# Squares for the query and key norm on ScalarE out of PSUM, and new weights in a kernel's ready-list

## What was changed

The square of each chunk moves from GpSimd, which read the bf16 copy, to ScalarE, which reads the PSUM bank itself with the function Square. A bank is now free when the square is done, not when the copy is. In the scheduler's model the durations of several operations and the urgency numbers are replaced. One wait is added ahead of a VectorE operation of the layer norm (`lsV`), for earlier VectorE work.

```diff
-                ops["qk", b, t, c] = ("PE", 1.72, [])
+                ops["qk", b, t, c] = ("PE", 1.95, [])
                 ops["qkA", b, t, c] = ("ACT", 0.6, [("qk", b, t, c)] + ([("rope2", b - 1, t)] if b else []))
-                ops["sq", b, t, c] = ("POOL", 1.08, [("qkA", b, t, c)])
+                ops["sq", b, t, c] = ("ACT", 0.62, [("qkA", b, t, c)])
...
-            ops["rope1", b, t] = ("DVE", 2.45, [("nrm", b, t), ("tbl", b)])
+            ops["rope1", b, t] = ("DVE", 3.8, [("nrm", b, t), ("tbl", b)])
...
-            ops["rope2", b, t] = ("DVE", 2.45, [("rope1", b, t), ("ropeP", b, t)])
+            ops["rope2", b, t] = ("DVE", 2.8, [("rope1", b, t), ("ropeP", b, t)])
...
-        ops["sc", n] = ("PE", 0.00084 * (cols + 128 * item_mask(n)[2]), new_w + ([("ex", n - 2)] if n > 1 else []))
-        ops["ex", n] = ("ACT", 1.08, [("sc", n)] + ([("av", n - 3)] if n > 2 else []))
+        ops["sc", n] = ("PE", 0.00055 * cols + 0.2 + 0.08 * item_mask(n)[2], new_w + ([("ex", n - 2)] if n > 1 else []))
+        ops["ex", n] = ("ACT", 1.11, [("sc", n)] + ([("av", n - 3)] if n > 2 else []))
...
-        ops["av", n] = ("PE", 0.00084 * cols, [("ex", n)] + new_p)
+        ops["av", n] = ("PE", 0.00105 * cols + 0.05, [("ex", n)] + new_p)
...
-    unit_end = {"qk": "qkA", "nrm": "nrmA", "bc": "bcV", "v": "vV", "wo": "woV", "lst": "lsV"}
+    unit_end = {"qk": "sq", "nrm": "nrmA", "bc": "bcV", "v": "vV", "wo": "woV", "lst": "lsV"}
...
-    for u, kinds in ((0, ("nmV", "sq", "tbl", "rot", "lst", "lsA", "lsV", "vV")), (0.5, ("nmA",)),
-                     (1, ("sc", "nrmV", "lq", "lqd")), (1.5, ("lap",)),
-                     (2, ("ex", "bc", "bcV", "ropeP", "qkA")), (3, ("nrm", "nrmA", "rope1")), (4, ("av", "woV")),
-                     (5, ("rope2", "lqP", "lax")), (7.5, ("lapP",))):
+    for u, kinds in ((-0.2, ("sq",)),
+                     (0, ("nmV", "tbl", "rot", "lst", "vV",)),
+                     (0.2, ("lsA",)),
+                     (0.3, ("nrmA",)),
+                     (0.5, ("nmA",)),
+                     (1, ("nrmV", "lq", "lqd",)),
+                     (1.5, ("lap",)),
+                     (2, ("bcV", "ropeP", "qkA", "rope1",)),
+                     (2.4, ("bc",)),
+                     (2.5, ("av",)),
+                     (2.9, ("lsV",)),
+                     (3, ("nrm",)),
+                     (4.3, ("woV",)),
+                     (5, ("rope2", "lqP", "lax",)),
+                     (6.5, ("ex", "sc",)),
+                     (7.5, ("lapP",))):
...
-            bank_free.append(("rw_a", 32, k[1] * 8 + k[2] * 4 + k[3] + 1))
+            bank_free.append(("sq_a", 32, k[1] * 8 + k[2] * 4 + k[3] + 1))
...
-                    e.wait_ge(S("sq_g"), 32 * l + 8 * b + 4 * t + 4)
+                    e.wait_ge(S("sq_a"), 32 * l + 8 * b + 4 * t + 4)
...
+                    if i:
+                        e.wait_ge(S("ld_v"), 4 * i)
...
+                elif kind == "sq":
+                    b, t, c = ev[1:]
+                    u = use[("qk", b, t, c)]
+                    e.wait_ge(S("fb_pe"), FB * l + u + 1)
+                    o = c * T + b * 512
+                    e.activation(out=qkf[t][:, o:o + 512], in_=P3[:, (u % 2) * 512:(u % 2) * 512 + 512],
+                                 func=AF.Square).then_inc(S("sq_a"), 1)
...
-                if kind == "sq":
-                    b, t, c = ev[1:]
-                    e.wait_ge(S("rw_a"), 32 * l + 8 * b + 4 * t + c + 1)
-                    r = raw[t][:, c * 512:(c + 1) * 512]
-                    e.tensor_tensor(out=qkf[t][:, c * T + b * 512:c * T + b * 512 + 512], in0=r, in1=r,
-                                    op=ALU.mult).then_inc(S("sq_g"), 1)
-                elif kind == "ropeP":
+                if kind == "ropeP":
```

More of the change, by code:

```diff
@@ L472, in build_program @@
             for c in range(4):
-                ops["qk", b, t, c] = ("PE", 1.72, [])
+                ops["qk", b, t, c] = ("PE", 1.95, [])
                 ops["qkA", b, t, c] = ("ACT", 0.6, [("qk", b, t, c)] + ([("rope2", b - 1, t)] if b else []))
-                ops["sq", b, t, c] = ("POOL", 1.08, [("qkA", b, t, c)])
+                ops["sq", b, t, c] = ("ACT", 0.62, [("qkA", b, t, c)])
                 ops["bc", b, t, c] = ("PE", 0.22, [("nrmA", b, t), ("rope2", b, t)])
                 ops["bcV", b, t, c] = ("DVE", 0.7, [("bc", b, t, c)])
-            ops["nrm", b, t] = ("PE", 0.87, [("sq", b, t, 3)])
+            ops["nrm", b, t] = ("PE", 0.5, [("sq", b, t, 3)])
             ops["nrmV", b, t] = ("DVE", 0.7, [("nrm", b, t)])
@@ L481, in build_program @@
             ops["rot", b, t] = ("SP", 3.0, [("qkA", b, t, 3)] + prev)
-            ops["rope1", b, t] = ("DVE", 2.45, [("nrm", b, t), ("tbl", b)])
+            ops["rope1", b, t] = ("DVE", 3.8, [("nrm", b, t), ("tbl", b)])
             ops["ropeP", b, t] = ("POOL", 4.4, [("rot", b, t), ("tbl", b)])
-            ops["rope2", b, t] = ("DVE", 2.45, [("rope1", b, t), ("ropeP", b, t)])
+            ops["rope2", b, t] = ("DVE", 2.8, [("rope1", b, t), ("ropeP", b, t)])
         for i in range(4):
-            ops["v", b, i] = ("PE", 1.72, [])
+            ops["v", b, i] = ("PE", 1.95, [])
             ops["vV", b, i] = ("DVE", 0.7, [("v", b, i)] + ([("av", pair_last[7])] if b == 3 else []))
         for m in range(8):
-            ops["wo", b, m] = ("PE", 0.87, [("nmV", 4 * b + 3)])
+            ops["wo", b, m] = ("PE", 1.0, [("nmV", 4 * b + 3)])
             ops["woV", b, m] = ("DVE", 0.7, [("wo", b, m)])
@@ L507, in build_program @@
             if q:
-                ops["lqd", b, q] = ("DVE", 2.2 if q == 3 else 1.4,
+                ops["lqd", b, q] = ("DVE", (2.5, 1.25, 1.95)[q - 1],
                                     [("lq", b, q)] + ([("lst", b - 1, 1)] if b and q == 1 else []))
@@ L511, in build_program @@
             ops["lapP", b, q] = ("POOL", 2.5, [("lsA", b), ("lap", b, q)])
-            ops["lax", b, q] = ("ACT", 1.3, [("lapP", b, q)])
+            ops["lax", b, q] = ("ACT", 1.6, [("lapP", b, q)])
         ops["lst", b, 0] = ("PE", 1.0, [("lqP", b)])
@@ L517, in build_program @@
         ops["lsA", b] = ("ACT", 1.35, [("lsV", b, 1)])
-    unit_end = {"qk": "qkA", "nrm": "nrmA", "bc": "bcV", "v": "vV", "wo": "woV", "lst": "lsV"}
-    unit_of = {end: k for k, end in unit_end.items() if end not in ("qkA", "nrmA")}
+    unit_end = {"qk": "sq", "nrm": "nrmA", "bc": "bcV", "v": "vV", "wo": "woV", "lst": "lsV"}
+    unit_of = {end: k for k, end in unit_end.items() if end not in ("sq", "nrmA")}
     unit_of["nrmV"] = "nrm"
     urgent = {}
-    for u, kinds in ((0, ("nmV", "sq", "tbl", "rot", "lst", "lsA", "lsV", "vV")), (0.5, ("nmA",)),
-                     (1, ("sc", "nrmV", "lq", "lqd")), (1.5, ("lap",)),
-                     (2, ("ex", "bc", "bcV", "ropeP", "qkA")), (3, ("nrm", "nrmA", "rope1")), (4, ("av", "woV")),
-                     (5, ("rope2", "lqP", "lax")), (7.5, ("lapP",))):
+    for u, kinds in ((-0.2, ("sq",)),
[14 more added lines that the diff above has]
+                     (7.5, ("lapP",))):
         for k in kinds:
             urgent[k] = u
-    for i, (k, b) in enumerate((("v", 0), ("qk", 2), ("qk", 0), ("v", 2), ("qk", 1), ("v", 1), ("wo", 0),
-                                ("qk", 3), ("v", 3), ("wo", 1), ("wo", 2), ("wo", 3))):
-        urgent[k, b] = 3.1 + 0.4 * i if i < 2 else 6 + 0.1 * i
+    for k, b, u in (("v", 0, 3.1), ("qk", 2, 3.5), ("qk", 0, 6.2), ("v", 2, 6.3), ("qk", 1, 6.4), ("v", 1, 6.5), ("wo", 0, 6.6), ("qk", 3, 6.7), ("v", 3, 6.8), ("wo", 1, 6.9), ("wo", 2, 7), ("wo", 3, 7.1)):
+        urgent[k, b] = u
     order = ready_order(ops, urgent, lambda k: (unit_end[k[0]],) + k[1:], unit_end, 2, {})
```

## The program it belongs to

```python
# x: (8, 2048, 1024); xn = layernorm(x)
s = mla(xn)                      # latent attention, 16 heads, causal
h = xn
for l in range(2):               # two layers of windowed attention and FFN
    t = shift_token(h)
    q, k, v = split(t @ wqkv[l], 3)          # 8 heads of 64
    q = q / max(norm(q), 1e-12) * qs[l]      # norm over a head's 64 columns
    k = k / max(norm(k), 1e-12) * ksc[l]
    q, k = rotary_xpos(q, k)                 # q*cos*scale + rotate_half(q)*sin*scale
    o = softmax(8 * q @ k.T in windows of 512, look back 1) @ v
    h = h + o @ wo[l]
    t = layernorm(shift_token(h)) * lg[l] + lb[l]
    a, g = split(t @ w1[l] + b1[l], 2)
    h = h + (a * gelu(g)) @ w2[l] + b2[l]
out = x + s * silu(h)
```

## Baseline

| | |
|---|---|
| time, median of three (least to greatest) | 2079.1 us (2075.04 to 2361.0) |
| profiled execution: its time, its span on the slowest core | 2073.54 us, 2071.6 us |
| granted TensorE clock, mean of a core | 0.961 to 0.969 |
| busy in the span: TensorE, ScalarE, VectorE, GpSimd | 93%, 51%, 39%, 26% |
| layer 1, 340 to 380 us: TensorE, VectorE, ScalarE, GpSimd busy of 40 us; clock | 34.16, 26.26, 22.43, 19.90; 0.83 |
| layer 1, 420 to 460 us: the same | 39.48, 15.18, 32.13, 9.53; 1.00 |
| layer 1, 500 to 540 us: the same | 34.42, 28.75, 33.88, 17.91; 0.96 |

### Its profile

How to read it: one execution, slowest core, us unless ns; L and a number is a source line. 1 busy time by engine, 2 the same in 40 slices (tenths; PEclk the granted TensorE clock), 3 DMA queues, 4 the chain that set the end, 5 groups by cost and what they waited for, 6 DMA issues and landing times.

```text
span 2071.6 us, 28732 instructions; the slowest of 8 cores (2058.9 to 2071.6 us)
## 1 busy us (share of the span) xinstructions
PE 1916.4 (93%) x8950; PEld 820.2 (40%) x8950; DVE 816.5 (39%) x1053; ACT 1048.8 (51%) x1372; POOL 542.8 (26%) x410
## 2 busy tenths in 40 slices
PE   5998797898899999999999799889999999999996
PEld 2443232343344444444444233334444444444443
DVE  2576646647653222222211764765222222222222
ACT  2667313577652388711341456855247751147780
POOL 0337337425552000000002733636100000000015
PEclk8999998899999999999999889999999999999998
DMA  8314732102036334344345210213733534464428
GB/s 214 91 31 93 203 103 51 41 11 52 11 62 122 60 71 99 63 82 72 60 80 110 51 31 18 45 21 55 128 58 77 105 74 81 72 154 90 81 81 261
DMA packets 98302, 169.10 MB, mean 82 GB/s; under 512 B 41840, under 2 KB 59376, under 8 KB 96624
## 3 DMA queue, kind: packets, MB, share of 16 engines
q0 software_dynamic: 19584, 84.94, 23.5%
q1 hardware_dynamic: 77280, 81.81, 14.4%
q10 hardware_dynamic: 1296, 0.52, 0.1%
HBM read 214.43 MB, written 29.36 MB: 118 GB/s over the span
## 4 chain that ended last, share of the span: by engine, by line
PE 73%; DVE 6%; issue 5%; DMA 5%; ACT 5%; POOL 3%; SPq 0%; ACTq 0%; DVEq 0%; POOLq 0%
PE P L982 24%; PE P L1007 13%; PE P L1024 6%; PE P L1041 5%; PE P L867 4%; PE P L875 3%; PE P L946 3%; PE P L898 3%; PE P L746 2%; DMA x_ld<-xT 2%; PE P L917 2%; PE P L927 2%; PE P L808 1%; ACT pm L1558 1%; PE P L771 1%
## 5 line engine op out<-in xcount | busy, mean ns | idle before, releaser
L982 PE MATMUL P<-XB,w1r 128*128 128x512 bf16 (+1 forms) x2752 | 597.6, 378 | 4.5 <-DVE mid L1314 4.0
L982 PEld LDWEIGHTS P<-XB,w1r 128*128 128x128 bf16 (+1 forms) x2752 | 268.2, 98 | 333.3 <-issue 9.9
L1558 ACT ACTIVATE pm<-P,bnd 128x1024 bf16<-128x1024 f32 (+1 forms) x320 | 305.6, 986 | 96.6 <-PE P L1024 92.9
L1007 PE MATMUL P<-mid,w2r 128*128 128x512 bf16 (+1 forms) x1408 | 352.9, 379 | 0.0
L1541 ACT ACTIVATE glu<-P,pcol 128x512 bf16<-128x512 f32 (+1 forms) x176 | 120.3, 687 | 369.2 <-PE P L982 368.4
L1314 DVE SCALAR_TENSOR_TENSOR mid<-P,pcol,glu 128x512 bf16<-128x512 f32 (+1 forms) x176 | 131.6, 749 | 402.5 <-ACT glu L1541 402.5
L1007 PEld LDWEIGHTS P<-mid,w2r 128*128 128x128 bf16 (+1 forms) x1408 | 132.9, 97 | 172.3 <-issue 30.2
L1481 ACT ACTIVATE PB<-P,bnd 128x1024 bf16<-128x1024 f32 x144 | 152.4, 1089 | 62.3 <-PE P L946 33.8
L1024 PE MATMUL P<-qh,kh 96*128 96x512 bf16 (+3 forms) x640 | 170.7, 347 | 6.6 <-ACT pm L1558 6.0
L1041 PE MATMUL P<-pm,vh 128*128 128x512 bf16 (+3 forms) x640 | 169.7, 346 | 4.1 <-DVE pm L1334 4.1
L1690 POOL DMA_DIRECT2D w1r<-w1h x80 | 43.0, 538 | 438.7 <-PE P L982 430.8
(11 more groups left out here) (157 smaller groups left out, 2269.8 us busy)
## 6 DMA issues: line engine op xcount, KB each, us to landing
w1r<-w1h POOLq DMA_DIRECT2D x88, 512.0 KB, 6.2
w2r<-w2h POOLq DMA_DIRECT2D x32, 704.0 KB, 6.8
x_ld<-xT SPq DMA_DIRECT2D x32, 256.0 KB, 5.4
out<-o_st SPq DMA_DIRECT2D x32, 256.0 KB, 4.7
y<-xT SPq DMA_DIRECT2D x3, 2048.0 KB, 17.0
QW<-wqkvh POOLq DMA_DIRECT2D x6, 1024.0 KB, 13.3
v_scratch<-vst SPq DMA_DIRECT2D x4, 1024.0 KB, 4.6
kc_scratch<-cst SPq DMA_DIRECT2D x8, 512.0 KB, 4.3
```

Source lines behind the costliest of these rows:

```text
L982: mm = e.matmul(bank(2 * (i % 3) + q)[0:mw, :], wb[:, k * 256 + q * 128:k * 256 + q * 128 + mw], xbc(k, tb * 512, 512), start=(k == 0), st ...
L1007: mm = e.matmul(bank(6 + j % 2), W2R[ch % 2][0:kp, k * 128:k * 128 + 128], mid[0:kp, k * 1024 + blk * 512:k * 1024 + blk * 512 + 512], sta ...
L1558: e.activation(out=pm[i % 3][:, lo:hi], in_=P1[:, (i % 2) * 1024 + lo:(i % 2) * 1024 + hi], func=AF.Exp, bias=bnd[:, 20:21], scale=MLA_SCA ...
```

## Forecast, written ahead of the run

TensorE was taken to bound the two attention stages, though not alone; 8 us, 3 us and 2 us made 13 us per layer, 26 us in all, from about 2077 to 2051 us, range 2018 to 2080 us.

## On the chip

New time over old: 1.0042, so close to no change.

The changed kernel takes 2087.5 us (median), against 2079.8 us for the kernel before in the same comparison; the ratio is 1.0042, with a 95% interval of 1.0029 to 1.0056. It leaves out three of the fourteen executions, slow ones that took over 100 us longer. Most of the loss lies in the two attention stages: 8.4 us of the 13.5 us by which the mean span of the eight cores differs between the two profiled executions. Of the rest, 1.0 us lies in the first FFN, and about 4 us before the first and behind the second stage, where the cores of one execution differ by several us.

The account below looks back on a forecast made before the run.

Parts of the forecast that it names:

- A better order around score, value and output matmuls gives 3 us per layer.: In the attention stages, a better order around the score, value and output matmuls was expected to gain 3 us per layer.
- GpSimd loses its squares, so the rotation ends earlier and half of the 17 us before the broadcasts comes back, 8 us per layer.: Of TensorE's roughly 17 us idle before the broadcast matmuls, half was expected back, 8 us per layer.
- VectorE's first rotation product takes 4 us beside a busy GpSimd and will shorten.: In the attention stage, VectorE's first rotation product, 3998 ns beside a busy GpSimd, was expected to shorten somewhat.
- The clock drops less often, 2 us.: In the attention stages, TensorE's clock was expected to drop less often, gaining 2 us per layer.
- The squares cost ScalarE 19 us per layer, which it has.: ScalarE gains 32 squares per layer, estimated at 0.6 us each, 19 us, with idle time in most of the stage.
- The way to a slower kernel that I had named: ScalarE becomes the limit late in the attention stage, scores starve; 2096 us if half the added 19 us counted; slower: chance 0.05.

## Looking back

### Why the prediction was wrong

**The main cause.** The kernel became slower by 0.42% because the new order brings VectorE to one rotation product too early, some 106 us into each attention stage. VectorE takes its instructions in a fixed order and waits there for GpSimd's product, while behind it stands a copy that would free a PSUM bank for TensorE. The two stand in the same sequence in the kernel before, but there GpSimd is done 2.75 us before VectorE comes to the place, and in the changed kernel 1.9 to 2.6 us after it (all cores, both layers). TensorE idles 2.67 us there in place of 1.18 us (one core, first layer), and its clock is at the lower level for part of the next 10 us (0.66 granted, against 1.00 before). Exchanging just these two instructions brings the changed kernel from a ratio of 1.0042 to 0.9990 of the kernel before. Of the 4.1 and 6.6 us by which the two stages became shorter with that, 2.8 and 3.2 us arise at the place itself; the rest, in the second stage in part ahead of the place, goes along with less time at the lower clock (45.1 and 36.7 us of a stage instead of 50.4 and 50.3), and why the clock differs away from the place stays open. The two halves of the change pull against each other: with the squares moved and the old order kept the kernel takes 2070.2 us (0.9958), and with the new numbers alone, squares left on GpSimd, 2101.9 us (1.0117; its eight cores took 23.2 us more in the mean, of which 14 are lost behind the attention stages, where TensorE waits for a layer norm and does not in the changed kernel).

**"A better order around score, value and output matmuls gives 3 us per layer."** This is the step that failed, and it has the wrong sign. I took it for granted that numbers closer to a trace give a better order. The order that the new numbers gave costs 0.84% over the old one with the squares on ScalarE in both (1.0042 against 0.9958), about 17 us, and 0.52% of that is the one pair. Where the other 0.3% lies was not tried. In all the forecast was 13 us less per layer; the stages became 5.3 and 3.1 us longer.

**"GpSimd loses its squares, so the rotation ends earlier and half of the 17 us before the broadcasts comes back, 8 us per layer."** The direction was right, the size wrong. With the squares moved alone, the idle time before the broadcasts fell from 16.4 to 13.3 us in the first stage and from 15.8 to 13.8 us in the second (mean of the eight cores), by 3.1 and 2.0 us and not 8. Nor is such time simply won: TensorE's idle time in all fell by only 1.3 and 0.3 us, since it waited for other things instead. With the new numbers alone the idle time before the broadcasts fell furthest, to 10.0 and 9.5 us, and those stages were 7.5 and 3.0 us longer. With the squares moved alone the stages became 3.4 and 3.7 us shorter in all.

**"VectorE's first rotation product takes 4 us beside a busy GpSimd and will shorten."** Not through the squares: with them moved and the old order kept it still took 4006 ns (3998 before). It is GpSimd's rotation product that it meets, and the order decides whether they meet; in the changed order it takes 2594 ns. Nor did the faster product help: at the place of the main cause VectorE came from it the sooner into the wait for GpSimd.

**"The clock drops less often, 2 us."** In the changed kernel it did not: 50.4 and 50.3 us of the two stages are at 1.2 GHz, against 47.7 and 51.6 us before. With the squares moved alone it did, 39.8 and 42.2 us. Half of such a stretch is lost work where TensorE is busy in it. It was busy in 41.8 and 45.1 us of them before and in 36.2 and 36.5 us with the squares moved alone, so 2.8 and 4.3 us were won that way, by this estimate from the clock records. The stages shortened by 3.4 and 3.7 us, so most of the squares' gain seems to have come through the clock; no run tried that apart.

**"The squares cost ScalarE 19 us per layer, which it has."** Right: they took 19.5 us in the first stage (32 at 0.6 us), and moving them alone made the kernel faster. The way to a slower kernel that I had named, a ScalarE at its limit with scores and exponentials left behind, began but is not what cost the time: TensorE's waits for exponentials rose from 1.7 and 1.4 us to 6.2 and 5.4 us per stage (mean of the eight cores), but its idle time in all rose by only 0.6 and 0.4 us, and with the two instructions exchanged these waits are still 5.5 and 6.2 us while the loss is gone.

Why the new order has VectorE too early there can be followed in the scheduler's own times, worked out from its code. In the model of the changed kernel GpSimd's product ends at 104.92 us, VectorE's second product starts at 105.15 us, and the copy can start only from 106.92 us. So nothing waits there, with 0.2 us to spare; in the model of the kernel before it was 3.2 us (86.36 and 89.55 us). The new model keeps 3.0 us for the DMA of the rotated half and 4.4 us for GpSimd's product, 7.7 us with the 0.16 us that it adds after each; from the end of the last copy of the queries at 389.38 us to the end of the product at 399.05 us the trace (core 3) has 9.7 us. For VectorE's first product the model has 3.8 us, about what it took in the kernel before (3.6 and 4.0 us), where the trace of the changed kernel shows 2.34 us. So on the chip GpSimd was late and VectorE early, each by more than the model had to spare, and VectorE stood waiting 2.02 us. Whether truer durations would give a better order was not tried.

### What to carry to other kernels

Durations read from a trace are sure to hold only for the order in which they were read: a product stretched by its neighbour is a property of the pair, and a schedule built from it can move the pair apart and then carries a number that is no longer true. A sequence that costs nothing in one order because an input is ready with time to spare can cost in another where the time to spare is gone; look for it where two engines hand over. Idle time before one kind of instruction is no measure of what can be won, since it can come back before another. After any reordering, follow the progress of the bounding engine against the old trace (here its weight loads, added up); a step between two moments points to the place, and one exchange there can be tried before the whole schedule is judged. Judge a change of placement and a change of order apart, since one can hide the other, as the 0.42% gained by the squares was hidden here.

### What the runs showed of the hardware that was not expected

When a rotation product of VectorE (two inputs in SBUF) and GpSimd's rotation product overlap, the one that started first keeps its time and the second bears the overlap. GpSimd first: 4.05 us, and VectorE 5.83 instead of 2.34 us, ending 2.15 us after GpSimd. VectorE first, by 1.43 us: 2.34 us, and GpSimd 4.83 instead of 4.05 us. So it is throughout the six traces where GpSimd is first (181 cases): GpSimd takes 4.05 to 4.07 us, and VectorE ends 2.15 to 2.28 us after it, whenever it began. The Trainium skill, "SBUF — State Buffer", section "Who interferes with whom", says that VectorE and GpSimd share a pair of ports under an exclusive lock and that issue order decides who blocks; these cases agree.

A wait of 2.67 us in place of 1.18 us (its size before) costs more than the difference of 1.5 us: the granted clock of the 10 us that hold its end and what follows was 0.66, against 1.00 in the 10 us behind the wait before, and TensorE issued columns worth 5.65 us at 2.4 GHz there in place of 9.39 us. With the wait at 1.39 us the clock was 0.83 and the columns were worth 6.93 us, in 10 us that hold the wait itself. In the 20 us from 100 to 120 us after the start of the stage the columns add up to 15.8 us in the kernel before, 12.5 us in the changed one and 15.7 us with the two instructions exchanged (core 3, first layer).
